# Expert lookup of a perceiver decoder on one core: the exponentials of z as powers on GpSimd instead of activations on ScalarE

## The chip, the cores and the metric

The kernel runs on one core of a Trainium2 chip. The metric is the device time of one launch in microseconds (us). A core has five engines that run side by side and meet at semaphores: PE (TensorE, matrix products), DVE (VectorE), ACT (ScalarE), POOL (GpSimd) and SP (SyncE, which here only issues DMAs). POOL also issues the indirect DMAs of this kernel, the gathers. Each engine works through its own instructions in order, so an instruction that waits holds up all that stands behind it on the same engine.

## The reference, cut to what matters

The program is a decoder of four layers (each a cross attention, a self attention and a feed-forward block) on an input of 2 x 128 tokens with 256 channels. The change lies in the feed-forward block of layer 2, called L2F in the kernel. It is a lookup of experts: every token picks, for each of 8 heads, 8 of 2048 experts, and each expert is one row of a table.

```python
scores, idx = lax.top_k(sim, K_PER_HEAD)
...
sc, pk = lax.top_k(all_scores, K_PER_HEAD)
indices = jnp.take_along_axis(all_indices, pk, axis=-1)
de = down_embed[indices]
ue = up_embed[indices]
z = jnp.einsum('btd,bthkd->bthk', h, de)
z = act(z * jax.nn.softmax(sc, axis=-1))
out = jnp.einsum('bthk,bthkd->btd', z, ue)
```

`act` is SiLU, z / (1 + exp(-z)). The exponential in it is what the change moves.

## The kernel before, in words

The 128 tokens of one batch element lie on the 128 partitions. The lookup is cut into 16 chunks, one for each batch element and head; a chunk has 8 gathers, one per chosen expert (line 2529, POOL). A gather fetches for each token one row of 384 numbers: 128 to be multiplied with h, and 256 to be added to x. The rows of a chunk go into one of four buffers (`rows`, order `ring`). From chunk 7 on the first gather of chunk n waits (line 2523) until DVE is done with chunk n-4, the last user of its buffer; chunks 0, 2, 8 and 12 wait also for the chosen indices (line 2517).

DVE does two things with a chunk. `products(n)` (lines 2741 to 2752) waits for its rows, multiplies them with h, sums to z (128 x 8) and multiplies by the softmax; its last instruction raises the semaphore `s_z`. `weighted_sum(n)` (lines 2754 to 2770) waits on `s_ze` for the exponentials, adds one, takes the reciprocal, multiplies by z, and adds the eight weighted rows to x one after the other (line 2765); its last instruction frees the buffer. The loop at line 2824 runs `products(n)` and then `weighted_sum(n-1)`, so the exponential of a chunk has the length of another chunk's work until it is asked for. The last chunk is cut into two pieces of 4 columns each, so there are 17 pieces (line 2248) and 17 exponentials.

Into the same DVE loop are written: ahead of `products(6)` the natural-order copy of h (line 2686) and `choose` for the second batch element's heads 0 to 3 (lines 2690 to 2731: the top-k search); ahead of `products(9)` `choose` for its heads 4 to 7, with the first half of the next block's layer norm (`moments3(0)`, line 2776) just ahead of it; and a few small steps at pieces 8, 9 and 12.

ACT makes the exponentials in `exp_z` (lines 2618 to 2621), as `Exp` of -z. Where each stands in ACT's order is written out by hand in `exp_step` (line 2247): twelve stand among the 32 steps in which ACT serves the next block (L3X, a cross attention whose keys, features and values PE computes alongside), the last five behind them.

PE works on L3X until its summary is done, then waits for the last z (line 2493), runs 18 small products on the identity (line 269) and finishes L3X. POOL has, besides the gathers, two inverse square roots for L3X's layer norm, made as powers (line 221): one behind the fourth gather of chunk 10 (line 2532), one behind all gathers (line 2534).

Of the kernel before, what the change touches and what calls it, by code (L numbers as in the profile page):

```python
# [15 lines left out]
ALU = mybir.AluOpType  # L16
ACT = mybir.ActivationFunctionType
# [6 lines left out]
P = 128  # L24
# [11 lines left out]
def hadamard(n):  # L36
    h = np.ones((1, 1), np.float32)
    while h.shape[0] < n:
        h = np.block([[h, h], [h, -h]]).astype(np.float32)
    return h  # L40


def rope_small():

    inv = 1.0 / 10000.0 ** (np.arange(0, 8, 2, dtype=np.float32) / 8)
    f = np.outer(np.arange(P, dtype=np.float32), inv)
    emb = np.concatenate([f, f], -1)
    sin = np.sin(emb).astype(np.float32)
    sin[:, :4] *= -1
    return np.cos(emb).astype(np.float32), sin  # L50


def rope_yarn():

    import math
    dim, base, factor, orig = 64, 10000.0, 40.0, 512
    ex = np.arange(0, dim, 2, dtype=np.float64) / dim
    extra = 1.0 / base ** ex
    inter = 1.0 / (factor * base ** ex)

    def corr(rot):
        return dim * math.log(orig / (rot * 2 * math.pi)) / (2 * math.log(base))
    low, high = max(math.floor(corr(32.0)), 0), min(math.ceil(corr(1.0)), dim - 1)
    if low == high:
        high = high + 0.001
    ramp = np.clip((np.arange(dim // 2, dtype=np.float64) - low) / (high - low), 0.0, 1.0)
    keep = 1.0 - ramp
    inv = inter * (1.0 - keep) + extra * keep
    f = np.outer(np.arange(P, dtype=np.float64), inv)

    def mscale(m):
        return 0.1 * m * math.log(factor) + 1.0
    msc = mscale(0.707) / mscale(0.0)
    return (np.cos(f) * msc).astype(np.float32), (np.sin(f) * msc).astype(np.float32)


def constants():
    i = np.arange(P)
    eye = np.eye(P, dtype=np.float32)
    cos8, sin8 = rope_small()  # L80
    cy, sy = rope_yarn()

    return {
        "ident": eye,
        "minus_half": np.full((P, 2 * B), -0.5, np.float32),
        "ones": np.ones((P, P), np.float32),
        "first_row": np.broadcast_to(i[:, None] == 0, (P, P)).astype(np.float32),
        "block16": (i[:, None] // 16 == i[None, :] // 16).astype(np.float32),
        "head16": (i[:, None] // 16 == np.arange(8)[None, :]).astype(np.float32),
        "head8": (i[:, None] // 8 == np.arange(16)[None, :]).astype(np.float32),  # L90
        "pair64": (i[:, None] // 64 == np.arange(34)[None, :] // 17).astype(np.float32),
        "causal": np.where(i[:, None] >= i[None, :], 0.0, NEG_LARGE).astype(np.float32),
        "before": (i[:, None] < i[None, :]).astype(np.float32),
        "of_trio": (i[:, None] % 32 // 8 == np.arange(1, 4)[None, :]).astype(np.float32),
        "first_of_32": (i[:, None] % 32 == 0).astype(np.float32),
        "hadamard": hadamard(P),
        "decay": np.exp(-np.arange(P, dtype=np.float32) / P)[:, None].astype(np.float32),
        "decay_row": np.broadcast_to(np.exp(-np.arange(P, dtype=np.float32) / P), (P, P)),
        "cos8": cos8, "sin8": sin8,
        "cos_tok": np.concatenate([cy, cy], 1), "sin_tok": np.concatenate([-sy, sy], 1),  # L100
        "eight": np.broadcast_to(np.arange(8, dtype=np.float32), (P, 8)),
    }

# [2073 lines left out]
NK, RH, TOP, EMB = 45, 8, 8, P + D  # L2177
# [19 lines left out]
def layer_L2F(env):  # L2197
# [4 lines left out]
    nc, w = env.nc, env.weights("L2F")  # L2202
# [31 lines left out]
    zz = L.sb("z", [P, 3, TOP])  # L2234
    ze, wt = L.sb("z_exp", [P, 3, TOP]), L.sb("expert_weight", [P, 3, TOP])
# [8 lines left out]
    chunks = [(b, h) for b in range(B) for h in range(RH)]  # L2244
    ring = [n % 3 for n in range(6)] + [(n + 3) % 4 for n in range(len(chunks) - 6)]
    last = len(chunks) - 1
    exp_step = {3: 0, 5: 1, 7: 2, 9: 3, 11: 4, 15: 5, 18: 6, 20: 7, 23: 8, 26: 9, 28: 10, 31: 11}
    pieces = [(n, 0, TOP) for n in range(last)] + [(last, 0, TOP // 2), (last, TOP // 2, TOP)]

    M = Layer(env, "L3X")  # L2250
# [27 lines left out]
    @block.sync  # L2278
    def _(sp):
        L.begin(sp)  # L2280
        env.load_weights(sp, "L3X")
        sp.dma_start(mask[:, :], env.dram["L3X_mask"]).then_inc(s_mask, 16)
        sp.wait_ge(s_simc, 5)
        sp.wait_ge(s_hnc, B)
        env.load_weights(sp, "L3A")
# [222 lines left out]
    @block.gpsimd  # L2508
    def _(pool):
        L.begin(pool)  # L2510
        nc.gpsimd.memset(vo[:, :, :], 1.0).then_inc(s_set, 1)
        head.gpsimd(pool)
        L.clear_previous(pool)
        for n, (b, h) in enumerate(chunks):
            r = ring[n]
            if (b, h) in [p[0:2] for p in parts]:
                pool.wait_ge(s_idx, [p[0:2] for p in parts].index((b, h)) + 1)
            if n == 1:
                pool.wait_ge(s_hn, 1)
            if n == 2:  # L2520
                pool.wait_ge(s_simc, 3)
            if r in ring[0:n]:
                pool.wait_ge(s_used, n - ring[0:n][::-1].index(r))
            elif r == 3:
                pool.wait_ge(s_simc, 5)
                pool.wait_ge(s_hn, B)
            for k in range(TOP):
                late = n == last and k >= TOP // 2
                pool.indirect_dma_start(out=rows[:, r, k, :], out_offset=None, in_=env.dram["L2F_embed"],  # L2529
                                        in_offset=bass.IndirectOffsetOnAxis(idx[:, b, h, k:k + 1], axis=0)).then_inc(  # L2530
                                            s_last if late else s_rows[r], 16)
                if n == 10 and k == TOP // 2 - 1:
                    rstd3[0].gpsimd(pool)
        rstd3[1].gpsimd(pool)

    @block.scalar
    def _(act):
# [31 lines left out]
        for j, bank in enumerate((bank_k, bank_e1)):  # L2569
            act.wait_ge(s_up, JOBS + j + 1)  # L2570
            for m in range(4):
                n = 4 * j + m
# [14 lines left out]
        def copy_keys(n, c):  # L2587
            act.wait_ge(s_k, 2 * n + c + 1)
            if n >= 2:
                act.wait_ge(s_f, 8 * (n - 1))  # L2590
            nc.scalar.activation(kT[:, n % 2, c, :], bank_k[:, :], ACT.Identity, bias=w3("bk")[:, c:c + 1]).then_inc(s_kc, 1)  # L2591
# [23 lines left out]
                act.wait_ge(s_yt, b + 1)  # L2615
                nc.scalar.activation(yT[:, :, :].rearrange("p k t -> p (k t)"), bank_t[:, 0:KC * P], ACT.Copy).then_inc(s_yT, 1)

        def exp_z(m):
            _, lo, hi = pieces[m]
            act.wait_ge(s_z, m + 1)  # L2620
            nc.scalar.activation(ze[:, m % 3, lo:hi], zz[:, m % 3, lo:hi], ACT.Exp, scale=-1.0).then_inc(s_ze, 1)

        env.wait_weights(act, "L3X")
        act.wait_ge(s_mask, 16)
        act.wait_ge(s_set, 1)
# [2 lines left out]
        for n in range(len(steps)):  # L2628
            act.wait_ge(s_f, 2 * n + 2)
            if n >= NB:  # L2630
                act.wait_ge(s_sum, n - NB + 1)
            nc.scalar.activation(kf[:, n % NB, :, :, :].rearrange("p j r f -> p r j f"),  # L2632
                                 pair[n % 2][:, :].rearrange("p (r j f) -> p r j f", r=2, j=NPAIR), ACT.Relu).then_inc(s_fc, 1)
            vh = vo[:, n % NB, 0:NH * VW].rearrange("p (h e) -> p h e", h=NH)
            nc.scalar.activation(vh[:, :, 16], env.const("ones")[:, 0:NH], ACT.Copy, scale=mask[:, n:n + 1])
            act.wait_ge(s_v, n + 1)
            nc.scalar.activation(vh[:, :, 0:16], bank_v[:, 0:D].rearrange("p (h e) -> p h e", h=NH), ACT.Copy,
                                 scale=mask[:, n:n + 1]).then_inc(s_vc, 1)
            if n == 0:
                act.wait_ge(s_sh, 2)  # L2640
                nc.scalar.activation(soft[:, 0, :, :], soft[:, 0, :, :], ACT.Exp, scale=-1.0).then_inc(s_se, 1)
            if n in exp_step:
                exp_z(exp_step[n])
            if n in (19, 28):
                part = 2 if n == 19 else 3
                b, lo, hi = parts[part]
                act.wait_ge(s_sh, part + 1)
                nc.scalar.activation(soft[:, b, lo:hi, :], soft[:, b, lo:hi, :], ACT.Exp, scale=-1.0).then_inc(s_se, 1)
            if n % 4 < KC and n // 4 + 1 < len(steps) // 4:
                copy_keys(n // 4 + 1, n % 4)  # L2650
            front(n - FRONT)
            if n == NT + 2:
                copy_kv(0)
        copy_kv(1)
        for n in range(4):
            finish(0, n, bank_k, bank_k, (bank_p0, bank_p1))
        for m in range(len(exp_step), len(pieces)):
            exp_z(m)
        finish(1, 0, bank_k, None, None)
        finish(1, 1, None, bank_k, None)  # L2660
        finish(0, 5, bank_kv[0], None, None)
# [1166 lines left out]

def build(nc, dram, out):
    cf = Fields([(n, a.shape[1]) for n, a in constants().items()])  # L3830
    with ExitStack() as stack:
        env = Env(nc, stack, dram, cf)
# [57 lines left out]
```

## Time and profile before

| | us |
|---|---|
| median of 3 runs | 1158.7 (1158.6 to 1161.41) |
| the profiled execution, its own time | 1159.83 |
| its span, first to last instruction | 1158.3 |
| POOL busy | 173.6 (15%) |
| DVE busy | 682.6 (59%) |
| ACT busy | 488.3 (42%) |
| PE busy | 1055.1 (91%) |

The busy shares are averages over twelve blocks that differ much. The block of the change lies between about 784 and 987 us of the span, and it is there that the rows further below are read. Times in rows are in us from the start of the span unless a column says ns.

### The profile page before, as it was taken

The numbers are of one execution on the slowest core, as the hardware profiler recorded it, in microseconds if no ns is written. First come the engines' busy times: TensorE is split into PE (matmuls) and PEld (weight loads), VectorE is DVE, ScalarE is ACT, GpSimd is POOL, SyncE is SP. The second block draws the span as 40 slices with busy tenths as digits, with TensorE's granted clock in tenths as the row PEclk, the third lists the DMA queues.
The fourth block names the chain that finished last, engine by engine and source line by source line (L and its number), as shares of the span: only waits on it lengthen the run. The fifth ranks groups of instructions, "written<-read, shape, count | busy, mean of one in ns | idle before, by whom it ended". The sixth has DMA issues, their size and how long they took to land.

```text
span 1158.3 us, 23033 instructions
## 1 busy us (share of the span) xinstructions
PE 1055.1 (91%) x9397; PEld 737.3 (64%) x9397; DVE 682.6 (59%) x1524; ACT 488.3 (42%) x1097; POOL 173.6 (15%) x176
## 2 busy tenths in 40 slices
PE   7989899998999899999999998898999980887998
PEld 6866566655886455555555665676676660776776
DVE  4544467765326867765566652646668988545332
ACT  2112157674322235555555676443445440142332
POOL 0002400000000000000000000002777775200000
PEclk9999989999999989999999999999999995988999
DMA  9211300001302100000000000202556553005661
GB/s 355 121 52 58 141 2 2 2 2 61 127 1 89 85 1 2 2 2 1 2 1 2 2 3 2 88 1 86 150 150 186 150 145 108 16 15 214 227 227 55
DMA packets 17015, 85.04 MB, mean 73 GB/s; under 512 B 3216, under 2 KB 4240, under 8 KB 13200
## 3 DMA queue, kind: packets, MB, share of 16 engines
q1 hardware_dynamic: 8720, 58.41, 13.2%
q0 software_dynamic: 8192, 25.17, 7.6%
q8 instruction: 75, 1.23, 0.4%
q14 instruction: 28, 0.23, 0.1%
HBM read 83.31 MB, written 0.26 MB: 72 GB/s over the span
## 4 chain that ended last, share of the span: by engine, by line
PE 69%; DVE 15%; POOL 7%; issue 5%; ACT 3%; DMA 1%; POOLq 0%; SPq 0%; DVEq 0%; ACTq 0%
PE L2X_bank_ring L1822 8%; PE L2X_bank_ring L1838 7%; PE L2X_bank_read L1852 6%; POOL L2F_rows L2529 5%; DVE x L2765 3%; PE L1X_banks_scores L940 3%; PE L2X_bank_ring L3734 3%; PE L3F_bank_y L3406 3%; PE L1X_bank_proj L3684 2%; PE L1A_bank_qk L1191 2%; PE L0X_bank_moments L474 2%; PE L0X_bank_k L463 2%; PE L3F_bank_gate_up L3366 2%; PE L1X_bank_read L956 2%; PE L2X_bank_ring L3749 2%
## 5 line engine op out<-in xcount | busy, mean ns | idle before, releaser
L2094 DVE TENSOR_REDUCE L2X_max_parts<-L2X_bank_ring 128x1 f32<-128x512 f32 x256 | 158.1, 682 | 84.0 <-PE L2X_bank_ring L1822 83.9
L2005 ACT ACTIVATE L2X_context_exp<-L2X_bank_ring 128x384 f32<-128x384 f32 (+1 forms) x384 | 144.0, 462 | 70.0 <-PE L2X_bank_ring L1838 67.3
L2529 POOL DMA_INDIRECT L2F_rows<-in_L2F_embed_dram,L2F_expert x128 | 130.8, 1022 | 56.2 <-issue 37.3
L1040 ACT ACTIVATE L1X_probs<-L1X_clipped,L1X_drop,L1X_keep 128x1024 f32<-128x1024 f32 x64 | 78.4, 1239 | 41.7 <-DVE L1X_clipped L1091 29.5
L1091 DVE TENSOR_SCALAR L1X_clipped<-L1X_banks_scores 128x1024 f32<-128x1024 f32 x64 | 75.3, 1219 | 33.6 <-PE L1X_banks_scores L940 30.7
L1852 PEld LDWEIGHTS L2X_bank_read<-L2X_context_exp,L2X_context_v_ones 128*32 128x32 f32 x2048 | 50.3, 109 | 44.4 <-issue 34.1
L1852 PE MATMUL L2X_bank_read<-L2X_context_exp,L2X_context_v_ones 128*32 128x128 f32 x2048 | 76.0, 277 | 1.1 <-ACT L2X_context_exp L2005 0.8
L2765 DVE SCALAR_TENSOR_TENSOR x<-L2F_rows,L2F_expert_weight,x 128x256 f32<-128x256 f32 x128 | 62.4, 487 | 4.6
L221 POOL TENSOR_TENSOR L2A_ln_var_inv_sqrt<-L2A_ln_var_plus_eps,consts 128x2 f32<-128x2 f32 x1 | 0.7, 696 | 349.3 <-DVE L2A_ln_var_plus_eps L216 349.3
L2632 ACT ACTIVATE L3X_k_features<-L2F_banks_pair 128x1024 f32<-128x1024 f32 x32 | 32.8, 1024 | 41.9 <-PE L2F_banks_pair L2400 41.9
L1822 PE MATMUL L2X_bank_ring<-L1X_kT,L2X_q_masked 32*128 32x512 f32 x224 | 47.1, 661 | 1.1 <-DVE L2X_q_masked L2121 1.1
L940 PE MATMUL L1X_banks_scores<-L1X_q_blocks,L1X_kT 32*128 32x256 f32 x512 | 38.6, 417 | 7.6 <-issue 3.4
L1838 PE MATMUL L2X_bank_ring<-L2X_q_and_max,L1X_kT 32*128 32x256 f32 (+1 forms) x384 | 41.5, 473 | 0.0
L956 PE MATMUL L1X_bank_read<-L1X_probs,L1X_v_ones 128*32 128x128 f32 x1024 | 39.8, 278 | 1.4 <-ACT L1X_probs L1040 1.4
L956 PEld LDWEIGHTS L1X_bank_read<-L1X_probs,L1X_v_ones 128*32 128x32 f32 x1024 | 24.5, 109 | 24.1 <-issue 21.6
L3542 DVE SCALAR_TENSOR_TENSOR L3F_silu<-L3F_tanh,L3F_bank_gate_up 128x192 f32<-128x192 f32 x17 | 6.0, 354 | 56.7 <-ACT L3F_tanh L3466 56.7
L463 PE MATMUL L0X_bank_k<-slot,ctxT 128*128 128x256 f32 x128 | 33.8, 412 | 5.3 <-DMA ctxT<-in_ctxT_dram 5.3
L2400 PE MATMUL L2F_banks_pair<-slot,L3X_kT 64*128 64x256 f32 x256 | 36.3, 402 | 0.8 <-ACT L3X_kT L2591 0.8
L2413 PE MATMUL L2F_bank_sim<-slot,ctxT 128*128 128x256 f32 x128 | 36.2, 405 | 0.0
L2424 PEld LDWEIGHTS L2F_bank_sim<-L3X_k_features,L3X_v_ones 128*34 128x34 f32 x512 | 25.8, 111 | 15.8 <-issue 15.8
L2750 DVE TENSOR_TENSOR L2F_rows<-L2F_rows,L2F_h 128x1024 f32<-128x1024 f32 (+1 forms) x17 | 19.9, 1169 | 26.4 <-DMA L2F_rows<-in_L2F_embed_dram,L2F_expert 26.1
L269 PE MATMUL L2F_bank_sim<-consts 128*128 128x128 f32 x52 | 8.9, 345 | 28.5 <-DVE L2F_z L2752 28.5
(668 smaller groups left out, 2157.8 us busy)
## 6 DMA issues: line engine op xcount, KB each, us to landing
L3F_expert_weights<-in_L3F_experts_dram SPq DMA_DIRECT2D x16, 1280.0 KB, 5.4
L0X_tokens<-in_L0X_tokens_dram SPq DMA_DIRECT2D x8, 512.0 KB, 15.1
ctxT<-in_ctxT_dram SPq DMA_DIRECT2D x7, 512.0 KB, 13.1
slot<-in_L1A_dram SPq DMA_DIRECT2D x1, 3584.0 KB, 11.3
slot<-in_L0F_dram SPq DMA_DIRECT2D x1, 3072.0 KB, 10.5
slot<-in_L1A_groups_dram SPq DMA_DIRECT2D x2, 1536.0 KB, 8.0
slot<-in_L2A_dram SPq DMA_DIRECT2D x1, 3072.0 KB, 11.3
slot<-in_L2F_dram SPq DMA_DIRECT2D x1, 2476.5 KB, 9.2
```

The source lines that it names most:

```text
L463: m = nc.tensor.matmul(bank_k[i % 3][:, u * D:(u + 1) * D], env.ctx(k, b, 2 * t + u), wk[:, k, :], start=(k == 0), stop=(k == KC - 1))
L940: i = nc.tensor.matmul(pair_s[(2 * n + r // 2) % NPAIR][:, at:at + 2 * P], kT[b][lo:lo + 32, c, t * P:(t + 1) * P], rhs, start=True, stop= ...
L956: i = nc.tensor.matmul(bank_o[32 * j:32 * j + 32, col:col + P], vop[:, t, h * VW:h * VW + 32], pr[:, u % NP, at:at + P], start=(t == 0 and ...
L1040: nc.scalar.activation(pr[:, u % NP, :], sc[:, u % NP, :], ACT.Exp, bias=drop[:, n:n + 1], scale=keep[:, n:n + 1]).then_inc(s_p, 1)
L1091: nc.vector.tensor_scalar(sc[:, u % NP, :], pair_s[u % NPAIR][:, :], CLIP, -CLIP, ALU.min, ALU.max).then_inc(s_cl, 1)
L1822: nc.tensor.matmul(bank[:, :], qm[32 * g:32 * g + 32, b, c, j, :], cT[s % SETS][32 * g:32 * g + 32, blk * 512:(blk + 1) * 512], start=True ...
L1838: nc.tensor.matmul(bank[:, 0:width(s)], cT[s % SETS][32 * g:32 * g + 32, t * P:(t + 1) * P], qx[32 * g:32 * g + 32, s % 2, 0:width(s)], st ...
L1852: i = nc.tensor.matmul(bank_o[32 * g:32 * g + 32, j * P:(j + 1) * P], cvp[:, t, h * VW:h * VW + 32], ex[:, n % NE, g, j * P:(j + 1) * P], ...
L2005: nc.scalar.activation(ex[:, n % NE, g, 0:width(s)], bank_of(s_e, done(n) + g + 1)[:, 0:width(s)], ACT.Exp, scale=SCALE).then_inc(s_e, 1)
L2094: nc.vector.tensor_reduce(parts[:, j, g, blk:blk + 1], bank_of(s_ft, n)[:, :], AX, ALU.max).then_inc(s_ft, 1)
L2529: pool.indirect_dma_start(out=rows[:, r, k, :], out_offset=None, in_=env.dram["L2F_embed"], in_offset=bass.IndirectOffsetOnAxis(idx[:, b, ...
L2765: i = nc.vector.scalar_tensor_tensor(out=env.x[:, b, :], in0=rows[:, r, k, P:EMB], scalar=wt[:, m % 3, k:k + 1], in1=env.x[:, b, :], op0=A ...
```

## The change

A constant table of exp(-1), 128 x 8, is added. The exponential of piece m is now a power on POOL, (1/e) to the z, for pieces 0 to 14 behind the fifth gather of the following chunk (the gather with k = 4), and for pieces 15 and 16 behind all gathers. POOL waits there for that piece's z. ACT's exponentials and their hand-written places are gone.

```diff
@@ constants
         "cos_tok": np.concatenate([cy, cy], 1), "sin_tok": np.concatenate([-sy, sy], 1),
+        "one_over_e": np.full((P, 8), np.exp(-1.0), np.float32),
         "eight": np.broadcast_to(np.arange(8, dtype=np.float32), (P, 8)),
@@ layer_L2F
     last = len(chunks) - 1
-    exp_step = {3: 0, 5: 1, 7: 2, 9: 3, 11: 4, 15: 5, 18: 6, 20: 7, 23: 8, 26: 9, 28: 10, 31: 11}
     pieces = [(n, 0, TOP) for n in range(last)] + [(last, 0, TOP // 2), (last, TOP // 2, TOP)]
@@ POOL
         L.clear_previous(pool)
+
+        def power_z(m):
+            _, lo, hi = pieces[m]
+            pool.wait_ge(s_z, m + 1)
+            nc.gpsimd.tensor_tensor(ze[:, m % 3, lo:hi], env.const("one_over_e")[:, lo:hi], zz[:, m % 3, lo:hi], ALU.pow).then_inc(s_ze, 1)
+
         for n, (b, h) in enumerate(chunks):
@@ POOL, behind each gather
                                             s_last if late else s_rows[r], 16)
+                if n and k == TOP // 2:
+                    power_z(n - 1)
                 if n == 10 and k == TOP // 2 - 1:
                     rstd3[0].gpsimd(pool)
+        for m in range(last, len(pieces)):
+            power_z(m)
         rstd3[1].gpsimd(pool)
@@ ACT
-        def exp_z(m):
-            _, lo, hi = pieces[m]
-            act.wait_ge(s_z, m + 1)
-            nc.scalar.activation(ze[:, m % 3, lo:hi], zz[:, m % 3, lo:hi], ACT.Exp, scale=-1.0).then_inc(s_ze, 1)
-
@@ ACT, in its 32 steps
-            if n in exp_step:
-                exp_z(exp_step[n])
@@ ACT, behind them
-        for m in range(len(exp_step), len(pieces)):
-            exp_z(m)
```

## Rows read from the trace of the kernel before

**Rows 1.** Span and mean granted TensorE clock of the core.

```profile
core 0: 1158.3 us, clock 0.969
```

**Rows 2.** The gathers' line: ns min/median/max; POOL's idle before them (us, times); landing.

```profile
L2529 POOL DMA_INDIRECT L2F_rows<-in_L2F_embed_dram,L2F_expert x128: 942/947/2000, 804.6 to 973.6; - x128
...
  issue: 37.3, 123
  DVE L2F_expert L2728: 17.6, 1
  DVE x L2765: 1.2, 4
...
DMA to landing us min/median/max: 3.0/3.1/3.2
```

**Rows 3.** Timeline of POOL: start, duration, instruction, idle before and its releaser.

```profile
804.61 1.18 POOL L2529 DMA_INDIRECT L2F_rows<-in_L2F_embed_dram,L2F_expert  x1 [17.64 <-DVE L2F_expert L2728]
...
914.19 0.95 POOL L2529 DMA_INDIRECT L2F_rows<-in_L2F_embed_dram,L2F_expert  x1 [0.30 <-issue]
915.15 0.60 POOL L221 TENSOR_TENSOR L3X_ln_var_inv_sqrt<-L3X_ln_var_plus_eps,consts 128x1 f32<-128x1 f32 x1
915.93 1.00 POOL L2529 DMA_INDIRECT L2F_rows<-in_L2F_embed_dram,L2F_expert  x1 [0.18 <-issue]
917.23 0.95 POOL L2529 DMA_INDIRECT L2F_rows<-in_L2F_embed_dram,L2F_expert  x1 [0.30 <-issue]
...
963.12 0.95 POOL L2529 DMA_INDIRECT L2F_rows<-in_L2F_embed_dram,L2F_expert  x1 [0.30 <-issue]
...
973.65 0.95 POOL L2529 DMA_INDIRECT L2F_rows<-in_L2F_embed_dram,L2F_expert  x1 [0.30 <-issue]
```

**Rows 4.** Timeline of DVE in the lookup.

```profile
878.12 0.29 DVE L2686 SCALAR_TENSOR_TENSOR L2F_h<-L2F_bank_sim,slot 128x128 f32<-128x128 f32 x1
...
887.42 1.22 DVE L2750 TENSOR_TENSOR L2F_rows<-L2F_rows,L2F_h 128x1024 f32<-128x1024 f32 x1
...
910.39 0.43 DVE L2776 BATCH_NORM_STATS2 L2F_ln_stats<-x 128x6 f32<-128x256 f32 x1
...
920.08 1.22 DVE L2750 TENSOR_TENSOR L2F_rows<-L2F_rows,L2F_h 128x1024 f32<-128x1024 f32 x1
...
955.65 1.23 DVE L2750 TENSOR_TENSOR L2F_rows<-L2F_rows,L2F_h 128x1024 f32<-128x1024 f32 x1 [3.18 <-DMA L2F_rows<-in_L2F_embed_dram,L2F_expert]
...
966.18 1.23 DVE L2750 TENSOR_TENSOR L2F_rows<-L2F_rows,L2F_h 128x1024 f32<-128x1024 f32 x1 [3.15 <-DMA L2F_rows<-in_L2F_embed_dram,L2F_expert]
...
968.78 0.17 DVE L2760 TENSOR_SCALAR L2F_z_exp<-L2F_z_exp 128x8 f32<-128x8 f32 x1
...
973.60 0.77 DVE L2750 TENSOR_TENSOR L2F_rows<-L2F_rows,L2F_h 128x512 f32<-128x512 f32 x1
...
980.01 0.69 DVE L2750 TENSOR_TENSOR L2F_rows<-L2F_rows,L2F_h 128x512 f32<-128x512 f32 x1
...
981.45 0.16 DVE L2752 TENSOR_TENSOR L2F_z<-L2F_z,L2F_softmax 128x4 f32<-128x4 f32 x1
...
984.22 0.17 DVE L2760 TENSOR_SCALAR L2F_z_exp<-L2F_z_exp 128x4 f32<-128x4 f32 x1
```

**Rows 5.** Timeline of PE: its wait for the last z.

```profile
981.67 6.74 PE L269 MATMUL L2F_bank_sim<-consts 128*128 128x128 f32 x36 [28.54 <-DVE L2F_z L2752]
```

**Rows 6.** The exponentials on ACT: ns min/median/max, first and last start, shapes.

```profile
L2621 ACT ACTIVATE L2F_z_exp<-L2F_z x17: 200/206/210, 828.5 to 981.6; 128x8 f32<-128x8 f32 x15, 128x4 f32<-128x4 f32 x2
```

**Rows 7.** Powers that POOL makes elsewhere, by width: ns min/median/max, start.

```profile
L221 POOL TENSOR_TENSOR L3X_ln_var_inv_sqrt<-L3X_ln_var_plus_eps,consts x2: 577/588/598, 915.2 to 987.8; 128x1 f32<-128x1 f32 x2
...
L221 POOL TENSOR_TENSOR L1F_mean_square_inv_sqrt<-L1F_mean_square_plus_eps,consts x1: 801/801/801, 363.7 to 363.7; 128x2 f32<-128x2 f32 x1
...
L221 POOL TENSOR_TENSOR L2A_latent_inv_sqrt<-L2A_latent_plus_eps,consts x1: 1007/1007/1007, 730.9 to 730.9; 128x4 f32<-128x4 f32 x1
L221 POOL TENSOR_TENSOR L2F_ln_var_inv_sqrt<-L2F_ln_var_plus_eps,consts x1: 698/698/698, 786.3 to 786.3; 128x2 f32<-128x2 f32 x1
```

**Rows 8.** The stretch 943 to 966 us: PE, PEld, DVE, ACT, POOL busy; then clock, DMA share, GB/s.

```profile
943.00:966.00 23.00, 7.31 (x74) 6.41 (x70) 15.80 (x35) 4.30 (x12) 17.66 (x18) 0.79 0.52 147
```

## Prediction, made blind

> **What bounds the kernel now.** I first read the gathers' own line [rows 2], because the change puts work into their queue. From the first to the last start, 127 steps take 169.04 us [rows 3], 1.331 us each; without the one power that stands among them (0.49, below) it is 1.327, or 10.62 for a chunk of eight. One gather keeps POOL 0.95 us and 0.30 of issue lies ahead of the next. Of POOL's idle time ahead of gathers 17.6 us is the start of the block, 37.3 is that issue gap, and only 1.2 in four places is put down to DVE, again 0.30 each: the same gap. So from 804.6 to 974.6 POOL has no free time at all, though the page gives it 15% of the span.
>
> Next, DVE's timeline [rows 4]: who waits for the gathers? Ahead of the products of chunks 13 and 14 DVE stands idle for 3.18 and 3.15 us, for the rows. The last gather of chunk 14 starts at 963.12 [rows 3]; DVE goes on at 966.18, 3.06 later, and from there has no idle time until the lookup's last instruction. Products take 2.60 (966.18 to 968.78), a weighted sum 4.82 (968.78 to 973.60). So the end of the lookup hangs on the start of chunk 14's last gather. PE is no bound there: it waits 28.54 us for the last z [rows 5], and L3X is finished only behind it. In 943 to 966 PE is busy for 7.31 of 23 us and DVE for 15.80 [rows 8].
>
> **ACT's part is worth nothing.** The 17 exponentials take 0.2 us each [rows 6], 3.5 in all. DVE asks for one only a chunk's work after its z, and no idle time on DVE in the rows ends with ACT. Those that go from ACT's steps could bring PE forward a little, and PE then waits longer for the last z: its cover is the 28.54 us. I take 0. The end of L3X's chain behind the lookup is the same work as before.
>
> **What a power costs on POOL.** One is in the gathers' queue already [rows 3]. Gather to gather over it is 915.93 - 914.19 = 1.74, against 0.95 + 0.30 = 1.25 without one: 0.60 of power adds 0.49, since the power starts right behind the gather and the gap behind it is 0.18 instead of 0.30. So a power adds its duration less 0.11. It too stands behind a wait for DVE that had long been met, so such a wait is in that price.
>
> No row has eight columns. The widths that are there [rows 7] take 0.58 to 0.60 for one column, 0.70 to 0.80 for two, 1.007 for four. From one to four columns that is 0.14 a column. From below: eight columns cost no less than one, 0.60. From above: eight times one column, 4.8. The nearest row is the four columns; from it the slope gives 1.007 + 4 x 0.14 = 1.57, and doubling it whole gives 2.01. I take 1.60, so 1.49 added for each.
>
> The Trainium skill has a figure that would make the width nearly free: GPSIMD Engine Reference, section on elementwise work side by side, gives some 2.6 cycles per element and core at 1.2 GHz for an addition of two tensors, so that seven more columns would be an estimated 0.015 us and the sum the one of the first rival. The trace speaks against it for powers, with 0.41 us between one and four columns.
>
> **How many count.** In POOL's queue ahead of chunk 14's last gather stand the powers of chunks 1 to 14, that is of pieces 0 to 13: 14 x 1.49 = 20.9 us. The one in chunk 15 delays only the last three gathers; the last starts 973.65 and lands some 3 later, while DVE comes to that piece at 980.01, so 3.3 us of room cover 1.49. The two powers of four columns (1.0) stand behind all gathers: DVE asks for the first only behind the last products, and for the second 2.6 us after the last z is there (981.61, 984.22) [rows 4]. Both are covered: 0.
>
> **The added wait.** POOL now stops behind the fifth gather of chunk n until z of chunk n-1 is there; behind it are queued three gathers of chunk n and all later ones. I count from the start C of a chunk. Rows of the chunk before are in DVE's hands at C + 3.06 - 1.33 = C + 1.73, and its z at C + 4.33. POOL is at the power at C + 4 x 1.327 + 0.95 = C + 6.26. So in an ordinary chunk there are 1.9 us to spare and the wait costs nothing.
>
> Twice DVE is late. Ahead of the products of chunk 6 stand the copy of h and the search, 878.12 to 887.42, 9.30 us [rows 4]. Counted from chunk 6's start: rows of chunk 5 at 1.73, products 2.60, weighted sum 4.82, search 9.30, products 2.60: z of chunk 6 at 21.05. POOL is there after a chunk with its power, 12.11, and 6.26 more: 18.37. It waits 2.7 us. Ahead of the products of chunk 9 stand moments and search, 910.39 to 920.08, 9.69: z at 21.44 after chunk 9's start, POOL at 18.37 + 0.49 (its own power in chunk 10) = 18.86, a wait of 2.6. Before, POOL ran ahead through both searches and DVE caught up out of filled buffers; that lead is what the wait takes away, and by chunk 13 DVE stands idle for rows again, so both are lost for good. The waits of chunk 8's and 12's first gathers for the indices are met earlier than these; the waits for a free buffer stay met, since POOL runs less far ahead. What moves later on the other engines (the load of the next weights, the layer norm of the first half, ACT's softmax of the last four heads by a us or two) has PE's 28.54 us as cover.
>
> **The sum.** 20.9 + 2.7 + 2.6 = 26.2 us. The span goes from 1158.3 [rows 1] to 1184.5, the profiled execution's own 1159.83 to 1186.0. That execution was 1.1 above the median of the runs; from the median I get 1184.9 and say 1185.
>
> **Rivals.**
> 1. Width is nearly free: a power of eight columns costs what one column costs, 0.60. Then 14 x 0.49 = 6.9, and the waits grow by what POOL comes earlier, to 3.7 and 3.6: 14.2 us, 1172.9. For it: part of the price (0.45 by the slope) does not depend on width. Against it: the four-column row. With all prices from 0.60 to 1.3 (1181) I give it 0.14.
> 2. The power is dearer than the slope: an exponent that differs in each element, where the rows have a constant one, or work beside DVE, could cost more. With 2.01 it is 14 x 1.90 + 2.3 + 2.2 = 31.1, 1189.8; with 2.5 it is 33.5 + 1.8 + 1.7 = 37.0, 1195.7; the far end of 4.8 gives 14 x 4.69 = 65.7, 1224. For it: two columns cost 0.70 in one place and 0.80 in another, so other things than width count. Against it: the one power beside a busy DVE took 0.60 against 0.58 alone. Above 2.0: 0.13.
> 3. Not slower: the pace of 1.25 is not POOL's own but that of what drains the gathers' queue. Then a power and a wait are time in which the queue empties, and the following gathers come closer than 1.25 until POOL has caught up; it decides wherever the gathers behind a power start closer than before. It would give 1158.7. Against it: behind the power that is there the next step is 1.30 (915.93 to 917.23), not shorter, landing is always 3.0 to 3.2 after issue [rows 2], and the DMA engines are at a share of 0.52 [rows 8]. 0.03.
>
> **How the numbers follow.** The forecast, a power of 1.3 to 2.0, has 0.70 and gives 1181 to 1190. The range is to leave out no more than two in ten: from 1173, the free width, to 1196, a power of 2.5. Less than 0.3%, 3.5 us, is what a measurement of this kernel can't tell from no change. Rival 3 holds all that isn't slower: 0.01 faster, 0.02 same, and 0.97 slower.
>
> **What the profile after would show.** POOL's powers of 128 x 8 near 1.6 us, gather to gather over one about 2.74, and POOL idle for z in two places only, in chunks 7 and 10, 2 to 3 us each. The last gather starts near 1001 instead of 973.65 (one power more is ahead of it than of the end), DVE's last products near 1006 instead of 980.01, PE's wait for the last z at about 54 us, and everything behind shifted alike. I am wrong if the powers fit between gathers without moving them, if their duration lies off 1.3 to 2.0, or if POOL waits for z in ordinary chunks as well.

## The result and the profile after

The changed kernel takes 1192.3 us in the median (8 runs, 1190.34 to 1194.9), the one before 1160.68 in the same comparison (8 runs, 1158.53 to 1163.49). The ratio is 1.0276 with a 95% interval of 1.026 to 1.0292: 32.0 us slower, 30.2 to 33.9. The profiled execution took 1195.1.

The span and the clock first, which answer to [rows 1].

```profile
core 0: 1193.5 us, clock 0.953
```

Next the gathers' line, which answers to [rows 2]: durations in ns min/median/max, then POOL's idle time ahead of them, then who waited for them, then landing.

```profile
L2535 POOL DMA_INDIRECT L2F_rows<-in_L2F_embed_dram,L2F_expert x128: 942/954/1577, 804.7 to 1007.4; - x128
...
  issue: 36.9, 127
  DVE L2F_expert L2729: 17.6, 1
...
  DVE L2F_rows L2751: 58.2, 12
...
DMA to landing us min/median/max: 3.0/3.1/3.3
```

Who waited for them in the kernel before:

```profile
  DVE L2F_rows L2750: 26.1, 7
```

The gathers start where they did, and the last one starts 33.7 us later (1007.35 instead of 973.65). DVE stood idle for rows before as well, ahead of 7 chunks and for 26.1 us; now it is ahead of 12 chunks and for 58.2 us, 32.1 more. DVE now follows POOL nearly all the way.

The powers' own line, with POOL's idle time ahead of them:

```profile
L2518 POOL TENSOR_TENSOR L2F_z_exp<-consts,L2F_z x17: 1002/1689/1933, 822.0 to 1013.6; 128x8 f32<-128x8 f32 x15, 128x4 f32<-128x4 f32 x2
...
  DVE L2F_z L2753: 10.0, 3
```

And POOL's timeline, which answers to [rows 3]: start, duration, instruction, idle before.

```profile
804.66 1.18 POOL L2535 DMA_INDIRECT L2F_rows<-in_L2F_embed_dram,L2F_expert  x1 [17.64 <-DVE L2F_expert L2729]
...
833.10 0.95 POOL L2535 DMA_INDIRECT L2F_rows<-in_L2F_embed_dram,L2F_expert  x1 [0.30 <-issue]
834.06 1.73 POOL L2518 TENSOR_TENSOR L2F_z_exp<-consts,L2F_z 128x8 f32<-128x8 f32 x1
835.98 1.25 POOL L2535 DMA_INDIRECT L2F_rows<-in_L2F_embed_dram,L2F_expert  x1 [0.19 <-issue]
...
898.67 1.66 POOL L2518 TENSOR_TENSOR L2F_z_exp<-consts,L2F_z 128x8 f32<-128x8 f32 x1 [2.63 <-DVE L2F_z L2753]
900.52 1.03 POOL L2535 DMA_INDIRECT L2F_rows<-in_L2F_embed_dram,L2F_expert  x1 [0.20 <-issue]
...
915.95 0.95 POOL L2535 DMA_INDIRECT L2F_rows<-in_L2F_embed_dram,L2F_expert  x1 [0.30 <-issue]
...
940.13 1.66 POOL L2518 TENSOR_TENSOR L2F_z_exp<-consts,L2F_z 128x8 f32<-128x8 f32 x1 [3.45 <-DVE L2F_z L2753]
...
994.96 0.96 POOL L2535 DMA_INDIRECT L2F_rows<-in_L2F_embed_dram,L2F_expert  x1 [0.30 <-issue]
```

An ordinary power (834.06) stands between two gathers without a wait. Only the two behind the searches wait for z, 2.63 and 3.45 us; the third wait, 3.95, is the last piece's and lies behind all gathers. The gather behind the ordinary power takes 1.25 us where most others take 0.95; behind the power that waited at 898.67 it takes 1.03.

DVE's timeline, which answers to [rows 4], at the first search, at the products of chunk 8 (whose last gather starts at 915.95), at the last whole chunk and at the last piece:

```profile
886.53 0.29 DVE L2687 SCALAR_TENSOR_TENSOR L2F_h<-L2F_bank_sim,slot 128x128 f32<-128x128 f32 x1
...
895.91 1.22 DVE L2751 TENSOR_TENSOR L2F_rows<-L2F_rows,L2F_h 128x1024 f32<-128x1024 f32 x1
...
920.16 1.23 DVE L2751 TENSOR_TENSOR L2F_rows<-L2F_rows,L2F_h 128x1024 f32<-128x1024 f32 x1 [5.49 <-DMA L2F_rows<-in_L2F_embed_dram,L2F_expert]
...
998.05 1.23 DVE L2751 TENSOR_TENSOR L2F_rows<-L2F_rows,L2F_h 128x1024 f32<-128x1024 f32 x1 [5.04 <-DMA L2F_rows<-in_L2F_embed_dram,L2F_expert]
...
1011.86 0.69 DVE L2751 TENSOR_TENSOR L2F_rows<-L2F_rows,L2F_h 128x512 f32<-128x512 f32 x1
```

Chunk 14's last gather starts at 994.96 instead of 963.12, 31.84 later; DVE goes on at 998.05 instead of 966.18, and comes to the last piece at 1011.86 instead of 980.01, 31.85 later. So the whole loss is made ahead of that gather, and the tail of the lookup neither adds to it nor gives anything back.

PE's waits, which answer to [rows 5], and ahead of them the first one's place in the kernel before:

```profile
951.19 1.94 PE L2460 MATMUL L2F_bank_sim<-L2F_pair_scores,L2F_sim 128*128 128x34 f32 x16 [0.78 <-ACT L2F_sim L2612]
```

```profile
970.28 3.63 PE L2460 MATMUL L2F_bank_sim<-L2F_pair_scores,L2F_sim 128*128 128x34 f32 x16 [19.28 <-DVE L2F_pair_scores L2797]
1013.52 7.04 PE L270 MATMUL L2F_bank_sim<-consts 128*128 128x128 f32 x36 [39.61 <-DVE L2F_z L2753]
```

PE's one long wait has become two, 19.28 for a step that DVE makes at piece 12, and 39.61 for the last z; together they are 30.3 us more than the 28.54 before.

The profiled execution is 2.8 us above its own median, and the piece of it that is too long stands behind the lookup: 3.3 us, nearly all in the self attention that follows. Stretches of four microseconds there, first in the kernel before and then in the changed one (columns: PE, PEld, DVE, ACT, POOL busy, clock, DMA share, GB/s):

```profile
999.84:1003.84 4.00, 2.38 (x18) 2.06 (x18) 2.27 (x9) 0.00 (x0) 0.69 (x1) 1.00 0.36 113
1003.84:1007.84 4.00, 3.31 (x16) 2.87 (x16) 1.17 (x2) 0.60 (x1) 0.43 (x1) 1.00 0.00 0
```

```profile
1031.68:1035.68 4.00, 2.40 (x18) 2.06 (x18) 2.25 (x9) 0.00 (x0) 0.70 (x1) 1.00 0.41 113
1035.68:1039.68 4.00, 3.31 (x9) 2.63 (x9) 0.00 (x0) 0.60 (x1) 0.00 (x0) 0.59 0.00 0
1039.68:1043.68 4.00, 4.00 (x21) 3.56 (x20) 3.53 (x3) 0.60 (x1) 2.79 (x1) 0.98 0.00 0
```

TensorE's granted clock is 0.59 of full speed in the second of the changed kernel's stretches, so for most of it at the lower of its two levels (1.2 instead of 2.4 GHz), at a place where it was 1.00 in the profile before; PE had been busy alike ahead of it, 2.40 and 2.38 of 4 us. About half of the 3.3 us lies there, most of the rest some 25 us further on, where the clock stays at the lower level for longer than before. The medians differ by 31.6 and the lookup by 31.8. Behind the lookup, from POOL's last inverse square root of L3X on, the nine profiles take from 170.5 us (the kernel before) to 174.5; it is 172.0 with no exponentials, whose queue on POOL is unchanged. So I put these 3.3 us down to the single execution and not to the change.

**Where the 31.8 us come from.** From the first gather's start to the start of chunk 14's last gather POOL's time is 158.51 before and 190.30 after. Added up over that stretch: powers 25.02 instead of 0.60, gathers 124.44 instead of 121.92, idle 40.27 instead of 35.66. That is 24.4 + 2.5 + 4.6 = 31.5, and the rest is rounding of starts. The idle part is two waits, 6.1, less 1.5 for the fourteen more gaps that are short because they stand behind a power.

### The profile page after: what moved, and what is told of

Read it like the earlier page. It is cut to its first block, busy times and chain, and to the rows that moved or that the text cites. A ratio compares the mean times of both kernels' runs of the same rounds, so it can differ in the third digit from the quotient of the medians.

```text
span 1193.5 us, 23033 instructions
## 1 busy us (share of the span) xinstructions
PE 1057.8 (89%) x9397; PEld 739.0 (62%) x9397; DVE 682.5 (57%) x1524; ACT 486.2 (41%) x1080; POOL 204.8 (17%) x193
## 3 DMA queue, kind: packets, MB, share of 16 engines
q8 instruction: 75, 1.23, 0.4%
## 4 chain that ended last, share of the span: by engine, by line
PE 67%; POOL 13%; DVE 10%; issue 6%; ACT 3%; DMA 1%; POOLq 0%; SPq 0%; DVEq 0%; ACTq 0%
POOL L2F_rows L2535 9%; PE L2X_bank_ring L1823 7%; PE L2X_bank_ring L1839 7%; PE L2X_bank_read L1853 6%; PE L1X_banks_scores L941 3%; PE L2X_bank_ring L3735 3%; PE L3F_bank_y L3407 2%; PE L1X_bank_proj L3685 2%; PE L1A_bank_qk L1192 2%; PE L0X_bank_moments L475 2%; PE L0X_bank_k L464 2%; PE L3F_bank_gate_up L3367 2%; PE L1X_bank_read L957 2%; PE L2X_bank_ring L3750 2%; POOL L2F_z_exp L2518 2%
## 5 line engine op out<-in xcount | busy, mean ns | idle before, releaser
L2535 POOL DMA_INDIRECT L2F_rows<-in_L2F_embed_dram,L2F_expert x128 | 133.7, 1044 | 54.6 <-issue 36.9
L2751 DVE TENSOR_TENSOR L2F_rows<-L2F_rows,L2F_h 128x1024 f32<-128x1024 f32 (+1 forms) x17 | 19.7, 1162 | 58.3 <-DMA L2F_rows<-in_L2F_embed_dram,L2F_expert 58.2
L2424 PEld LDWEIGHTS L2F_bank_sim<-L3X_k_features,L3X_v_ones 128*34 128x34 f32 x512 | 25.8, 111 | 15.8 <-issue 15.5
```

## The experiments

Theory: POOL has no free time in the lookup, so 14 powers count at full price, and two waits for z come on top. Rivals: the price is the waits alone, or the move off ScalarE, or a fixed price for switching POOL between gathers and arithmetic. In each run I read two numbers: the time, and the stretch from the first gather to chunk 14's last one. The stretch is free of what the clock does in other blocks, but each is that of one profiled execution. Edits are shown against the kernel before, but for the powers behind the eighth gather (against the changed kernel) and the last three (against the powers beside).

| kernel | first gather | chunk 14's last | stretch | against before | timed against before (95%) |
|---|---|---|---|---|---|
| before | 804.61 | 963.12 | 158.51 | | |
| changed | 804.66 | 994.96 | 190.30 | +31.8 | +32.0 (30.2 to 33.9) |
| powers behind the eighth gather | 804.16 | 981.07 | 176.91 | +18.4 | +19.6 (16.4 to 22.9) |
| waits alone | 810.08 | 977.59 | 167.51 | +9.0 | +6.6 (4.3 to 9.1) |
| powers beside | 804.44 | 988.37 | 183.93 | +25.4 | +25.8 (21.8 to 29.7) |
| no exponentials | 803.79 | 963.72 | 159.93 | +1.4 | +0.5 (-1.7 to 2.6) |
| one-column powers beside | 805.43 | 972.55 | 167.12 | +8.6 | +7.4 (4.9 to 10.1) |
| products beside | 805.26 | 966.68 | 161.42 | +2.9 | +1.4 (-1.5 to 4.2) |
| powers beside, eighth gather | 803.73 | 981.84 | 178.11 | +19.6 | +18.6 (15.6 to 21.6) |

The timed column is the ratio less one, times the median of before in that comparison (1160.7, 1161.8 or 1163.1).

### No exponential anywhere

```diff
-            if n in exp_step:
-                exp_z(exp_step[n])
...
-        for m in range(len(exp_step), len(pieces)):
-            exp_z(m)
...
-            dve.wait_ge(s_ze, m + 1)
-            chain(nc.vector.tensor_scalar(ze[:, m % 3, lo:hi], ze[:, m % 3, lo:hi], 1.0, None, ALU.add))
+            dve.wait_ge(s_z, m + 1)
+            chain(nc.vector.tensor_scalar(ze[:, m % 3, lo:hi], zz[:, m % 3, lo:hi], 1.0, None, ALU.add))
```

> The kernel before with no exponential at all: VectorE adds one to z itself and waits for nothing of another engine there, ScalarE's 17 instructions and their waits are gone. This leaves out the exponential in SiLU. My theory: the exponentials on ScalarE are off the path, so the time stays within 1.5 us of before. Rival, ScalarE's exponentials or their waits hold something up: 2 us or more below before.

Ratio 1.0004 (0.9985 to 1.0022). Taking the exponentials away altogether gains nothing that can be measured (at most 1.7 us by the interval), so moving them off ScalarE has gained next to nothing by ScalarE's part. POOL's queue is the same as before here, and yet the 119 gathers of the stretch take 123.33 us together instead of 121.92: so much can differ between two executions.

### Powers beside, waited for by nobody

```diff
+        "one_over_e": np.full((P, 8), np.exp(-1.0), np.float32),
...
+    spare = L.sb("spare", [P, 16, TOP])
...
+                if n and k == TOP // 2:
+                    nc.gpsimd.tensor_tensor(spare[:, n, 0:8], env.const("one_over_e")[:, 0:8], env.const("eight")[:, 0:8], ALU.pow)
```

> The kernel before with 15 powers of 8 columns on POOL, behind the same fifth gathers, of two constant tables into a spare tile, nobody waits. My theory: POOL has no free time, so 14 of them count, at 1.83 us each by the changed kernel's trace: 26 us above before. Rival, the price comes from exponents that differ or from the hand-over between engines: well under 20 us above before. Rival, the cost of the change is in the waits and in ScalarE's part: near 0.

Ratio 1.0222 (1.0188 to 1.0256). The powers alone, with ScalarE's exponentials still there, cost 25.8 us, four fifths of the change. The spare power's line, ns min/median/max:

```profile
L2535 POOL TENSOR_TENSOR L2F_spare<-consts x15: 1673/1729/2592, 821.8 to 996.1; 128x8 f32<-128x8 f32 x15
```

The median is 1729 ns where the changed kernel has 1689. Here the exponents are the eight numbers 0 to 7, there they are the data: exponents that differ in each element are not dearer.

### The waits alone

```diff
+                if n and k == TOP // 2:
+                    pool.wait_ge(s_z, n)
```

> The kernel before with POOL's wait for z of the chunk before, behind each fifth gather, and no power; ScalarE still makes the exponentials. My theory: two waits of about 4 us each, in chunks 7 and 10, longer than with the powers since POOL comes there earlier, lost for good: 8 us above before. Rival, POOL's lead makes them up: 0 to 1 us.

Ratio 1.0057 (1.0037 to 1.0078). POOL's timeline at the two places:

```profile
888.96 0.94 POOL L2529 DMA_INDIRECT L2F_rows<-in_L2F_embed_dram,L2F_expert  x1 [0.30 <-issue]
895.97 0.94 POOL L2529 DMA_INDIRECT L2F_rows<-in_L2F_embed_dram,L2F_expert  x1 [6.07 <-DVE L2F_z L2754]
...
932.65 0.94 POOL L2529 DMA_INDIRECT L2F_rows<-in_L2F_embed_dram,L2F_expert  x1 [4.95 <-DVE L2F_z L2754]
```

The waits are 5.8 and 4.6 us beyond the usual gap, longer than the 4 that I expected for each, and the stretch grows by 9.0 (10.4 of waiting, less 1.4 by which the gathers are shorter in this execution). The rival, that the lead makes them up, falls. Waits and powers do not simply add (9.0 + 25.4 is more than 31.8), since with powers in its queue POOL comes later to the wait and stands there for less, 6.1 us instead of 10.4.

### Powers behind the eighth gather

```diff
-                if n and k == TOP // 2:
+                if n and k == (TOP - 1 if n < last else TOP // 2):
                     power_z(n - 1)
```

> Powers behind the eighth gather instead of the fifth, but for the last chunk. My theory: the two waits for z (2.63 and 3.45 us in the changed kernel's trace) are gone, since z of chunks 6 and 9 is there by then, and only 13 powers instead of 14 stand ahead of chunk 14's last gather: 6.1 + 1.9 = 8 us less than the changed kernel, 24 us above the one before. Rival, the waits are made up later out of filled buffers and cost nothing: 1.9 us less than the changed kernel, 30 above before.

Ratio 1.0169 (1.0141 to 1.0197): 19.6 above before. The waits ahead of chunk 14's last gather are gone as expected, but the gain is larger than mine by 4.4 us: the 24 that I expected lies outside the interval. POOL's timeline around a power:

```profile
860.59 0.96 POOL L2535 DMA_INDIRECT L2F_rows<-in_L2F_embed_dram,L2F_expert  x1 [0.31 <-issue]
861.57 1.67 POOL L2518 TENSOR_TENSOR L2F_z_exp<-consts,L2F_z 128x8 f32<-128x8 f32 x1
863.42 1.02 POOL L2535 DMA_INDIRECT L2F_rows<-in_L2F_embed_dram,L2F_expert  x1 [0.18 <-issue]
864.75 1.03 POOL L2535 DMA_INDIRECT L2F_rows<-in_L2F_embed_dram,L2F_expert  x1 [0.30 <-issue]
```

The gather behind the power takes 1.02 instead of 1.25. The 119 gathers of the stretch take 119.77 us together, against 124.44 in the changed kernel and 121.92 before. So the place decides not only whether POOL waits, but also how long the gathers take: 4.7 us of difference to the changed kernel, which is most of the part that I had not counted. The next run tests that without any wait.

### Powers beside, behind the eighth gather

```diff
-                if n and k == TOP // 2:
+                if n and k == (TOP - 1 if n < last else TOP // 2):
                     nc.gpsimd.tensor_tensor(spare[:, n, 0:8], env.const("one_over_e")[:, 0:8], env.const("eight")[:, 0:8], ALU.pow)
```

> The powers beside, behind the eighth gather instead of the fifth but for the last chunk, nobody waits; 13 of them ahead of chunk 14's last gather. Theory now, that the place also sets how long the gathers near the power take (1.02 us behind it instead of 1.25, and no longer gather of 1.4 two places on): about 18 us above before, as in the run behind the eighth with the exponentials moved. Rival, that run gained only by its waits: one power less than the powers behind the fifth, 23 to 24 us above before.

Ratio 1.016 (1.0134 to 1.0186): 18.6 above before, and the rival's 23 to 24 lies outside. With no wait in either kernel, the eighth place is 5.8 us better in the stretch than the fifth: one power less ahead of the end, 2.5 us of shorter gathers (120.81 against 123.31), and powers themselves shorter, by this line against the one above:

```profile
L2535 POOL TENSOR_TENSOR L2F_spare<-consts x15: 1669/1680/1685, 824.9 to 990.9; 128x8 f32<-128x8 f32 x15
```

### Powers of one column, and products of eight

```diff
-                    nc.gpsimd.tensor_tensor(spare[:, n, 0:8], env.const("one_over_e")[:, 0:8], env.const("eight")[:, 0:8], ALU.pow)
+                    nc.gpsimd.tensor_tensor(spare[:, n, 0:1], env.const("one_over_e")[:, 0:1], env.const("eight")[:, 0:1], ALU.pow)
```

> As the run with the powers beside, but each power has one column instead of eight. My theory, price by width: 0.60 less 0.1, 14 of them: 7 to 8 us above before, and the power's row near 0.6 us. Rival, the price is fixed for the instruction and its switch away from gathers: 25 us above before as with eight columns.

```diff
-                    nc.gpsimd.tensor_tensor(spare[:, n, 0:8], env.const("one_over_e")[:, 0:8], env.const("eight")[:, 0:8], ALU.pow)
+                    nc.gpsimd.tensor_tensor(spare[:, n, 0:8], env.const("one_over_e")[:, 0:8], env.const("eight")[:, 0:8], ALU.mult)
```

> As the run with the powers beside, but a product of 128 x 8 in place of the power. My theory: it is the power itself that costs by width, a product of eight columns is about as long as a one-column power or shorter: 2 to 8 us above before, and no slow gather of 1.25 behind it if that belongs to the power. Rival, any work of eight columns costs alike: 25 us.

The ratios are 1.0064 (1.0042 to 1.0087) and 1.0012 (0.9987 to 1.0036). The two lines, first the powers of one column and then, in the second fence, the products:

```profile
L2535 POOL TENSOR_TENSOR L2F_spare<-consts x15: 574/622/799, 822.8 to 980.3; 128x1 f32<-128x1 f32 x15
```

```profile
L2535 POOL TENSOR_TENSOR L2F_spare<-consts x15: 215/252/1063, 822.6 to 974.4; 128x8 f32<-128x8 f32 x15
...
843.91 0.25 POOL L2535 TENSOR_TENSOR L2F_spare<-consts 128x8 f32<-128x8 f32 x1
844.32 1.16 POOL L2531 DMA_INDIRECT L2F_rows<-in_L2F_embed_dram,L2F_expert  x1 [0.15 <-issue]
```

A power of one column costs 0.62 and one of eight 1.73: 0.16 a column. A product of eight columns costs 0.25. The products beside cost 1.4 us by the timed runs, a little less than the 2 to 8 that I expected, and the interval reaches from nothing to 4.2. So there is no large fixed price for switching POOL between gathers and arithmetic, and a product of the same width in the same place is nearly free; it is the power that costs. The slower gather behind it is seen with the product too (1.16, behind 10 of the 15), so that part does not belong to powers alone, against what I had written.

None of these kernels beats the one before: what counts is POOL's queue, and each version of the change puts powers into it.

## Why the prediction was right

**Sign, place and range.** 1192.3 lies inside 1173 to 1196, and the loss is where it was put: in POOL's queue ahead of chunk 14's last gather. But it is 7.3 us above the 1185 that I said, and outside the 1181 to 1190 that I gave to a power of 1.3 to 2.0 us, although the power came out at 1.74. That it still lies in the range is luck in part: the upper end stood for a power of 2.5, and not for what was missing. Rival 3, that the gathers' pace is not POOL's own, is out: the powers alone shifted the queue by 25.4 us.

**ACT's part worth nothing.** Shown, to within some 2 us, by the run without exponentials.

**The price of a power.** I had 1.60 from the slope between one and four columns. The 14 powers of the stretch take 24.3 us, 1.74 each: 0.14 too low, 1.9 us over all. The slope was nearly right (0.14 against 0.16 a column). About half of the 0.14 comes with the place, since behind the eighth gather the same power takes 1.66 to 1.68; the other half is mostly the slope. Less 0.11 for the gaps was right, at 0.10. Gather to gather over an ordinary power it is 2.88 (833.10 to 835.98) where I had 2.74. Rival 1, the free width, falls by the one-column run: 8.6 us in the stretch against 25.4. The Trainium skill's figure for an addition of two tensors (GPSIMD Engine Reference, section on elementwise work side by side) does not carry over to the power: 0.16 us a column is far from it. The product's 0.25 us for eight columns, in the run with products beside, does not speak against the figure; no run has a product of another width.

**The powers that count.** 14, and the three in and behind chunk 15 cost nothing, as said: the shift at chunk 14's last gather is 31.84 and at DVE's last piece 31.85.

**The waits.** Forecast 2.7 and 2.6, measured 2.63 and 3.45, in chunks 7 and 10 and nowhere else that counts. The second is longer mainly because the rows of chunk 8 came into DVE's hands 4.21 us after its last gather's start (915.95 to 920.16), where I had 3.06; such a longer way shows in one to three chunks of each trace. That the waits are lost for good, the run with waits alone shows.

**What was missing.** I took the gathers as unchanged. They take 2.5 us more in the stretch: the 14 behind the powers take 3.6 more than 0.95 each, and all the others together 1.1 less than in the kernel before. The single power of the kernel before did not show it: the gather behind it took 1.00 [rows 3]. The 2.5 is a loose number, since with no power of eight columns in the queue the same gathers take from 120.52 us (waits alone) to 123.33 (no exponentials); the longer gathers behind powers are seen in every trace that has them in the fifth place. Together: 1.9 for the power, 2.5 for the gathers, 0.8 for the waits, and small rests make up the 5.6 us between the forecast 26.2 and the stretch's 31.8.

**PE's wait.** I said about 54 us in one; it is 19.28 and 39.61. The step of L3X that needs DVE's work at piece 12 is late now, which I had not named, and the cover that I had named, the wait for the last z, hides it.

## What to carry to other kernels

An engine with a busy share of 15% can be the bound of its stage: compare its starts one by one, gap for gap, before work is moved to it, and price the move in that stage. When an in-order queue is given a wait for the engine that it feeds, the lead which it had built up over that engine is lost, even if the wait looks short; put such a wait as late as its consumer allows. A price taken from one instance in a queue covers the instruction, but not what it does to its neighbours, nor what the other engines do beside it; leave room for those in the range.

## What the runs showed of the hardware that I had not expected

- Most gathers take 0.95 us, and about one in ten takes 1.25 to 2.00, in the kernel before as in the changed one (there without those behind powers). In the traces nearly all of these long ones start while DVE makes the first step of the products, the multiplication of the rows by h (1.22 us). In the nine traces 121 gathers start while at least 0.14 us of it are left, and 117 of them end 0.81 to 0.84 us after it has ended; of the other four two end 0.90 after it, and two take 0.95 as if it were not there. Two lines show it, of the kernel before and of the changed one; DVE's multiplications run from 966.18 for 1.23 us [rows 4] and from 998.05 for 1.23 us, so the gathers end 0.81 and 0.83 us behind them:

```profile
966.87 1.35 POOL L2529 DMA_INDIRECT L2F_rows<-in_L2F_embed_dram,L2F_expert  x1 [0.30 <-issue]
```

```profile
998.74 1.37 POOL L2535 DMA_INDIRECT L2F_rows<-in_L2F_embed_dram,L2F_expert  x1 [0.30 <-issue]
```

- A gather behind a power of eight columns takes 1.21 to 1.27 us if DVE is adding weighted rows both when the power starts and when the gather does (26 gathers in four traces); of the 34 others 32 take 1.01 to 1.04, and the last two start within a multiplication and take 1.32 and 1.33. Behind a product it is 1.16 to 1.17 (10 gathers) against 0.98 to 0.99 (5), by the same division; behind a power of one column it is 0.99 to 1.00 whatever DVE does. So the place counts by what DVE does beside it: behind the fifth gather DVE is mostly adding, behind the eighth it mostly stands idle for rows. The changed kernel's trace has both cases. At 898.67 (shown further above, with the gather at 900.52) the additions start only after the power, at 899.14; at 911.24 they have been running since 909.88:

```profile
899.14 4.13 DVE L2766 SCALAR_TENSOR_TENSOR x<-L2F_rows,L2F_expert_weight,x 128x256 f32<-128x256 f32 x8
...
909.88 4.13 DVE L2766 SCALAR_TENSOR_TENSOR x<-L2F_rows,L2F_expert_weight,x 128x256 f32<-128x256 f32 x8
```

```profile
911.24 1.69 POOL L2518 TENSOR_TENSOR L2F_z_exp<-consts,L2F_z 128x8 f32<-128x8 f32 x1
913.12 1.27 POOL L2535 DMA_INDIRECT L2F_rows<-in_L2F_embed_dram,L2F_expert  x1 [0.19 <-issue]
```

- With powers behind the eighth gather few gathers meet much of DVE's multiplication, and the 119 of the stretch take 119.77 and 120.81 us, against 124.44 and 123.31 with powers behind the fifth. Both points are read from the traces; no run changes DVE's work by itself, so that DVE's work is the cause is not shown by an edit.
